# Attention: two groups of heads share one bank of value products, a new order of tiles and visits; the spectral and the swiglu layer in one block

## What was changed

- A stationary side of the value products has 18 columns: V and ones of one group beside nine zeros. Each pair of heads (of an even and of the next odd group) is kept as 27 columns, v 1 | zeros | v 1; an even group takes columns 0 to 17, an odd one 9 to 26. Both groups add into one bank, which is copied, turned and inverted once for two groups.
- The tiles of scores and of maxima come in another order, and the visits stand at other steps. "turn" and the inverse and division come two groups later, "shift" (the maxima into Q) later too.
- The QKV layer copies V in two strided copies, and its V scratch in DRAM is 27/18 as large; the roots share a buffer with the squares.
- The swiglu layer is no block of its own: VectorE, GpSimd and ScalarE take its first four steps after couples 4 to 7 of the spectral layer, TensorE follows behind its last output; it borrows the spectral layer's buffers.

```diff
-SCORE_PAIRS = [(0, (0,), (1,)), (0, (2,), (3,)), (1, (0,), (1,)), (1, (2,), (3,)), (2, (0, 2), (1, 3)), (3, (0, 2), (1, 3))]
-MAX_PAIRS = [(0, (0, 2), (1, 3)), (1, (0, 2), (1, 3)), (2, (0,), (1,)), (2, (2,), (3,)), (3, (0,), (1,)), (3, (2,), (3,))]
+SCORE_PAIRS = [(1, (0,), (1,)), (2, (0, 2), (1, 3)), (0, (0,), (1,)),
+               (0, (2,), (3,)), (3, (0, 2), (1, 3)), (1, (2,), (3,))]
+MAX_PAIRS = [(3, (0,), (1,)), (2, (2,), (3,)), (3, (2,), (3,)),
+             (2, (0,), (1,)), (0, (0, 2), (1, 3)), (1, (0, 2), (1, 3))]
...
+IN_GROUP = [(1, 1, "score", "values", 0), (1, 2, "max_odd", "values", 1), (1, 3, "max", "values", 2),
+            (1, 3, "max", "values", 3), (1, 5, "score", "copy", 0), (2, 0, "max_odd", "invert", 0),
+            (2, 0, "max_odd", "divide", 0), (2, 0, "max_odd", "turn", 0)]
+IN_BATCH = [(1, 0, "max", "copy_shift", 1, 1), (1, 0, "max", "shift", 1, 1), (2, 0, "max", "turn_all", 0, 1),
+            (2, 0, "max_odd", "copy_all", 0, 1), (3, 0, "max", "shift", 0, 0), (3, 0, "max_odd", "copy_shift", 0, 0),
+            (3, 0, "max_odd", "add", 0, 1), (3, 0, "max_odd", "project", 0, 1)]
...
+                for later, step, ahead, kind, n in IN_GROUP:
+                    of, back = (g - later) % GROUPS, int(g < later)
+                    if (step, ahead) == (k, part) and (kind == "values" or of % 2 == 1):
+                        yield kind, of, n, back
...
+            def value_columns(g, j, kt, p):
+
+                at = g % 2 * (HD + 1)
+                return V[:, p, kt, GROUP * (g // 2) + j, at:at + 2 * (HD + 1)]
...
                     for j in range(GROUP):
-                        last = nc.tensor.matmul(pv_bank[32 * j:32 * j + HD + 1, kt * P:T], V[:, p, kt, GROUP * g + j, :], E[g % 2][kt][:, j, :],
-                                                start=(kt == 0), stop=(kt == NT - 1))
+                        last = nc.tensor.matmul(pv_bank[32 * j:32 * j + 2 * (HD + 1), kt * P:T], value_columns(g, j, kt, p), E[g % 2][kt][:, j, :],
+                                                start=(kt == 0 and g % 2 == 0), stop=(kt == NT - 1 and g % 2 == 1))
...
-                nc.vector.tensor_copy(v1[:, p, :, :, 0:HD],
-                                      v_bank[:, :].rearrange("p (t h d) -> p t h d", t=NT, h=HEADS)).then_inc(v1_ready, 1)
+                nc.vector.tensor_copy(pairs[:, :, 0:HD], taken[:, :, 0, :])
+                nc.vector.tensor_copy(pairs[:, :, 2 * (HD + 1):3 * HD + 2], taken[:, :, 1, :]).then_inc(v1_ready, 1)
...
+            swiglu = swiglu_vector(dve)
             for k in range(COUPLES):
                 y_stats(k)
+                if k >= AHEAD:
+                    swiglu.step(k - AHEAD)
+            swiglu.rest(COUPLES - AHEAD)
...
-PHASES = [first_layer, qkv_layer, attention_layer, expert_layer, spectral_layer, swiglu_layer]
+PHASES = [first_layer, qkv_layer, attention_layer, expert_layer, spectral_and_swiglu_layers]
```

More of the change, by code:

```diff
@@ L79, in constant_table, with __init__, step, steps @@
     return c.astype(np.float32)
-def pipeline(eng, depth, *stages, unroll=2, lead=None):
[L86 to L101, removed]
+class Pipeline:
+    def __init__(self, eng, depth, *stages, unroll=2, lead=None):
+        self.eng, self.depth, self.stages, self.unroll = eng, depth, stages, unroll
+        self.lead = lead or -(-(depth + 1) // unroll) * unroll
+    def step(self, step):
+        for s, work in self.stages:
+            if 0 <= step - s < B:
+                work((step - s) // self.unroll, (step - s) % self.unroll)
+    def steps(self, first, last):
+        for step in range(first, last):
+            self.step(step)
+    def rest(self, first=0):
+        self.steps(first, self.lead)
+        if self.lead < B:
+            with self.eng.Fori(0, (B - self.lead) // self.unroll) as i:
+                for n in range(self.unroll):
+                    for s, work in self.stages:
+                        p = (n - s) % self.unroll
+                        work(i + (self.lead + n - s - p) // self.unroll, p)
+        self.steps(B, B + self.depth - 1)
+def pipeline(eng, depth, *stages, unroll=2, lead=None):
+    Pipeline(eng, depth, *stages, unroll=unroll, lead=lead).rest()
 class Linear:
@@ L239, in weight_loads @@
     yield w["skip_w"][:, :], bcast_rows(io["D_skip"])
-    for t in range(NT):
-        yield w["out_b"][:, t * D:(t + 1) * D], bcast_rows(io["WC_b"])
+    yield w["out_b"][:, :], bcast_rows(io["WC_b"])
     yield w["wg"][:, :].bitcast(I32), io["w_gateT"][:, :]
@@ L694, in order_of_work @@
 def order_of_work():
     for g in range(GROUPS):
-        before, back = (g - 1) % GROUPS, int(g == 0)
         for k in range(STEPS):
[L700 to L718, removed]
+            for part in ("score", "max", "max_odd"):
+                yield part, g, k, 0
+                for later, step, ahead, kind, n in IN_GROUP:
+                    of, back = (g - later) % GROUPS, int(g < later)
+                    if (step, ahead) == (k, part) and (kind == "values" or of % 2 == 1):
+                        yield kind, of, n, back
+                for group, step, ahead, kind, n, back in IN_BATCH:
+                    if (group, step, ahead) == (g, k, part):
+                        yield kind, n, 0, back
@@ L721 @@
 SCORE_RING, MAX_RING = 3, 4
 SCORE_SLOTS, MAX_SLOTS = [], []
+IN_SCORE_RING, IN_MAX_RING = ("score", "shift", "turn_all"), ("max", "project", "turn")
 for _kind, _g, _k, _back in order_of_work():
[L724 to L731, removed]
@@ L732 @@
-    if _kind == "project":
-        MAX_SLOTS += [("project", 0, 0, _back)]
+    for _ring, _slots in ((IN_SCORE_RING, SCORE_SLOTS), (IN_MAX_RING, MAX_SLOTS)):
+        if _kind in ("score", "max") and _kind in _ring:
+            _slots += [(_kind, _g, 2 * _k, 0), (_kind, _g, 2 * _k + 1, 0)]
+        elif _kind in _ring:
+            _slots += [(_kind, _g, 0, _back)]
+    if (_kind, _g, _k) == ("project", 0, 0):
+        MAX_SLOTS += [("skipped", 0, 0, 0)] * 1
 assert len(SCORE_SLOTS) % SCORE_RING == 0 and len(MAX_SLOTS) % MAX_RING == 0
@@ L742, in happens @@
         return True
-    if kind in ("max", "max_odd", "shift"):
+    if kind in ("max", "max_odd", "shift", "copy_shift"):
         return 0 <= b + 1 - back < B
@@ L1374, in _, with swiglu_layer, sync_program, vector_program @@
                      (3, lambda i, p: combine(i, p, 2)), (3, lambda i, p: combine(i, p, 3)))
+def swiglu_layer(nc, io, X, ident, minus_half, bank, sb, sem, w, x_ready, banks_taken, spare):
+    HC = HIDDEN // P
+    STAGES = 8
+    wd, wg_parts, wu_parts = w["wd"], w["parts"]["wg"], w["parts"]["wu"]
+    stats, moments = sb("s4_stats", [P, NT, 6]), sb("s4_moments", [P, 2, 2, NT, 2])
+    stats2 = sb("s4_stats2", [P, NT, 6])
+    ve, rstd, offset = (sb(f"s4_{x}", [P, 2, 2, NT]) for x in ("ve", "rstd", "offset"))
+    xl, z = spare["xl"], spare["z"]
+    xT = spare["xT"]
+    x_parts = [sb(f"s4_x_part{n}", [P, 2, T], F32R) for n in range(2)]
+    x_high, x_split = sem("s4_x_high"), sem("s4_x_split")
+    silu, hid = spare["silu"], spare["hid"]
+    var1, rstd1, var2, rstd2 = sem("s4_var1"), sem("s4_rstd1"), sem("s4_var2"), sem("s4_rstd2")
+    xl_ready, turned, xT_ready = sem("s4_xl_ready"), sem("s4_turned"), sem("s4_xT_ready")
+    gate_ready, up_ready, silu_ready = sem("s4_gate_ready"), sem("s4_up_ready"), sem("s4_silu_ready")
+    hid_ready, y_ready = sem("s4_hid_ready"), sem("s4_y_ready")
+    z_ready, added, stored = sem("s4_z_ready"), sem("s4_added"), sem("s4_stored")
+    xT_bank, y_bank, gate_bank, up_bank = bank[0], bank[2:4], bank[4:6], bank[6:8]
+    out_dram = io["out"].rearrange("b (t p) f -> p (b t) f", p=P)
+    def sync_program(sp):
+        with sp.Fori(0, B) as b:
+            sp.wait_ge(added, b + 1)
+            sp.dma_start(out_dram[:, bass.ds(b * NT, NT), :], tiles(X, b)).then_inc(stored, 16)
+        sp.wait_ge(stored, 16 * B)
+    def vector_program(dve):
+        def split_high(i, p):
+            b = 2 * i + p
+            dve.wait_ge(xT_ready, b + 1)
+            dve.wait_ge(up_ready, counted(HC * (b - 1)))
+            keep_high(nc.vector, x_parts[0][:, p, :], xT[:, p, :]).then_inc(x_high, 1)
+        def x_stats(i, p):
+            b = 2 * i + p
+            dve.wait_ge(rstd1, counted(b - 1))
+            if isinstance(b, int):
+                dve.wait_ge(x_ready, COUPLES if b >= STAGES else b // 2 + 1)
+            layer_stats(nc, dve, tiles(X, b), stats, moments[:, p, 0, :, :])
+            nc.vector.tensor_scalar(ve[:, p, 0, :], moments[:, p, 0, :, 1], LN_EPS, None, ALU.add).then_inc(var1, 1)
+        def gate(i, p, c):
+            b = 2 * i + p
+            dve.wait_ge(y_ready, counted(b - 1))
+            dve.wait_ge(silu_ready, HC * b + c + 1)
+            dve.wait_ge(up_ready, HC * b + c + 1)
+            nc.vector.tensor_tensor(hid[:, p, c, :], silu[:, (p + c) % 2, :], up_bank[(p + c) % 2][:, :], ALU.mult).then_inc(hid_ready, 1)
+        def y_stats(i, p):
+            b = 2 * i + p
+            dve.wait_ge(y_ready, b + 1)
```

(105 more changed lines are left out.)

301 lines of the change are left out of this document (95 added, 206 removed).

## What the kernel has to compute

```python
x = x + _layernorm(_L0_attn_ref(_layernorm(x), ...))
x = x + _layernorm(_L0_ffn_ref(_layernorm(x), ...))    # attention and experts
x = x + _layernorm(_L1_attn_ref(_layernorm(x), ...))   # spectral
x = x + _layernorm(_L1_ffn_ref(_layernorm(x), ...))    # swiglu

# attention, inside _L0_ffn_ref: q, k are rms-normed per head
scores = jnp.einsum('bhqd,bhkd->bhqk', q, k) * HD ** (-0.5)
scores = jnp.where(causal[None, None], scores, -jnp.inf)
attn = jax.nn.softmax(scores, axis=-1)
ao = jnp.einsum('bhqk,bhkd->bhqd', attn, v).transpose(0, 2, 1, 3).reshape(B, T, C) @ wo.T
ao = ao.at[:, :, :M].set(0.0)
x = x + ao

# swiglu
gate = jnp.einsum('bsd,hd->bsh', x, wg)
up = jnp.einsum('bsd,hd->bsh', x, wu)
return jnp.einsum('bsh,dh->bsd', jax.nn.silu(gate) * up, wd)
```

## Baseline

| what | value |
|---|---|
| time, median of 3 runs | 1538.79 us (1538.68 to 1541.53) |
| profiled execution: its time, its span | 1540.31 us, 1538.5 us |
| TensorE matmul busy | 1251.6 us, 81% |
| VectorE busy | 1142.8 us, 74% |
| ScalarE busy | 949.9 us, 62% |
| GpSimd busy | 635.2 us, 41% |
| mean granted TensorE clock | 0.914 of full |

### One profiled run, no edit

How to read it: one execution, slowest core, us unless ns; L and a number is a source line. 1 busy time by engine, 2 the same in 40 slices (tenths; PEclk the granted TensorE clock), 3 DMA queues, 4 the chain that set the end, 5 groups by cost and what they waited for, 6 DMA issues and landing times. The chain is left out here.

```text
span 1538.5 us, 35478 instructions
## 1 busy us (share of the span) xinstructions
PE 1251.6 (81%) x10504; PEld 799.2 (52%) x10504; DVE 1142.8 (74%) x3640; ACT 949.9 (62%) x1879; POOL 635.2 (41%) x842
## 2 busy tenths in 40 slices
PE   5747754999999999999996999999999466055996
PEld 3433322444444444444443888888888322035885
DVE  6758766778787887778753688888887758884773
ACT  7847771777777777777674655555555483065663
POOL 6767852333333333333333123223222450075675
PEclk9979995999999999999997999999999778557999
DMA  8003551011111111111100000000000000000011
GB/s 202 14 16 137 183 176 37 32 56 59 61 50 54 57 55 54 50 55 57 56 14 1 1 1 1 1 0 0 0 1 1 1 1 0 1 0 1 28 35 48
DMA packets 49857, 61.51 MB, mean 40 GB/s; under 512 B 6499, under 2 KB 39398, under 8 KB 49766
## 3 DMA queue, kind: packets, MB, share of 16 engines
q1 hardware_dynamic: 49766, 60.41, 12.5%
HBM read 38.12 MB, written 21.50 MB: 39 GB/s over the span
## 5 line engine op out<-in xcount | busy, mean ns | idle before, releaser
L1000 DVE TENSOR_REDUCE a_neg<-bank 128x1 f32<-128x384 f32 (+3 forms) x768 | 421.5, 595 | 111.7 <-PE bank L884 108.6
L973 ACT ACTIVATE a_E<-bank 128x512 f32<-128x512 f32 (+2 forms) x768 | 362.7, 529 | 153.0 <-PE bank L869 145.7
L1041 POOL TENSOR_SCALAR_AFFINE_SELECT a_E<-a_E 128x512 f32<-128x512 f32 x256 | 162.9, 637 | 300.4 <-ACT a_E L973 299.4
L876 PE MATMUL bank<-K,Q 48*128 48x128 bf16 (+3 forms) x1024 | 158.7, 310 | 55.3 <-DVE a_neg L1000 37.9
L925 PE MATMUL bank<-a_E,V 128*9 128x512 f32 (+3 forms) x2048 | 187.3, 438 | 0.1
L869 PE MATMUL bank<-Q,K 51*128 51x512 bf16 (+3 forms) x1024 | 159.8, 306 | 16.2 <-ACT a_E L973 9.0
L869 PEld LDWEIGHTS bank<-Q,K 51*128 51x128 bf16 x1024 | 48.3, 93 | 184.7 <-ACT a_E L973 125.0
L884 PE MATMUL bank<-maskb,identb 64*128 64x128 bf16 x2048 | 140.8, 222 | 0.0
L884 PEld LDWEIGHTS bank<-maskb,identb 64*128 64x128 bf16 x2048 | 107.0, 98 | 36.3 <-issue 2.3
L1214 ACT ACTIVATE e_G<-bank 128x512 f32<-128x512 f32 x112 | 65.4, 598 | 73.6 <-PE bank L1169 73.6
L1184 PEld LDWEIGHTS bank<-down,e_H 128*128 128x128 f32 x768 | 93.1, 191 | 3.9
(11 more groups left out here) (289 smaller groups left out, 2797.4 us busy)
## 6 DMA issues: line engine op xcount, KB each, us to landing
qk_parts<-q_parts SPq DMA_DIRECT2D x16, 768.0 KB, 4.8
Q<-qk_parts SPq DMA_DIRECT2D x64, 96.0 KB
K<-qk_parts SPq DMA_DIRECT2D x64, 96.0 KB
v_ones<-q_v SPq DMA_DIRECT2D x16, 288.0 KB, 5.1
V<-v_ones SPq DMA_DIRECT2D x16, 288.0 KB, 4.9
X<-in_x SPq DMA_DIRECT2D x8, 512.0 KB, 7.1
Q<-qk_parts SPq DMA_DIRECT2D x64, 64.0 KB
K<-qk_parts SPq DMA_DIRECT2D x64, 64.0 KB
```

The source lines that it names most:

```text
L876: return nc.tensor.matmul(bank_of_max(("max", g, 2 * k + x, 0))[:, at:at + wide], Q[rows, mp, h // 2, qt * P:(qt + 1) * P], K[rows, mp, h ...
L973: nc.scalar.activation(E[g % 2][kt][:, heads[0]:heads[-1] + 1:2, :], bank_of_score(("score", g, 2 * k + x, 0))[:, 0:len(heads) * wide].rea ...
L1000: nc.vector.tensor_reduce(out=neg[:, 1 - p, qt, x, pair:pair + nh], in_=bank_of_max(("max", g, 2 * k + x, 0))[:, 0:nh * wide].rearrange("p ...
L1041: nc.gpsimd.affine_select(out=E[g % 2][kt][:, :, 0:P], in_=E[g % 2][kt][:, :, 0:P], compare_op=ALU.is_ge, fill=0.0, base=0, pattern=[[0, G ...
```

## Forecast, written ahead of the run

The prediction took TensorE to bound the attention, 32.3 of 35 us. It summed 1538.8 - 20 - 12 - 10 + 2 to about 1495 and, the order's share being a guess, set 1499 us, range 1478 to 1524.

## Timing with the edit

The kernel now needs 4.3% less time.

The changed kernel took 1474.65 us (median of 4 runs, 1471.32 to 1482.2) against 1538.82 us before: a ratio of 0.957, with a 95% interval of 0.955 to 0.960. The profiled execution has a span of 1469.5 us against 1538.5; it is the fastest of its kernel's runs, so the traces differ by 69 us where the medians differ by 64.

The account below looks back on a forecast made before the run.

Parts of the forecast that it names:

- the boundary: Spectral to swiglu layer: statistics and norms done among couples 4 to 7, first gate product about 10 us sooner.
- two terms in the attention: Attention: two of four turns per batch removed, about 20 us; new order of tiles, 12 us.
- the guess in them: Attention: the new order's share, called a guess, for which 1499 us was set instead of about 1495.
- the order of tiles and visits: Attention: the new order spreads long and short tiles and was expected to bring 12 us in all.
- The matmuls' wait for VectorE to empty a bank of maxima: Attention: TensorE's largest named wait, 1.6 us per batch; half expected back, 12 us in all.
- The turns: Attention: two of four per batch removed at 0.66 us of TensorE each, about 20 us over 16 batches.
- The QKV layer: QKV layer: the copy of V becomes two and its stores grow by half, 2 us added.
- Wide stationary sides: Attention's value products: as many columns streamed as before, only the stationary side wider, so left at their price.
- The forecast way to end slower: Attention: TensorE waits for maxima in Q and banks, 3.5 us per batch or 56 us, about 1553 us; slower 0.08.

## Looking back

### Why the prediction was right in its direction and wrong in its size

The forecast was 1499 us (1478 to 1524) and the kernel took 1474.65 us. The direction and the boundary were right; two terms in the attention were mis-sized, one of them for the wrong reason, and the terms add up to 1498.8 us, not to the 1495 us written there, so nothing was set aside for the guess in them.

**The main cause of the outcome is the attention, 59.6 of the 69 us between the traces, and in it the order of tiles and visits.** With sharing kept, the old order took 1504.4 us and the new one 1474.7 us: 29.7 us. Without sharing it was 37.3 us (1516.1 to 1478.8). I had put 12 us on it. The step that failed: I sized it by TensorE's waits for VectorE to empty a bank of maxima, as the largest named wait of a matmul, and took half. What goes with the order is another wait: with sharing kept and both orders old, the weight loads waited 128.9 us in 400 us for ScalarE to empty banks of scores, in the changed kernel 59.8 us; without sharing it was 118.6 and 55.0 us. The kernel before had 89.0 us of it. I read only the idle time of matmuls, 2.7 us in 35, and took the busy 32.3 us for a floor. It was none: with sharing undone in both, the new order ran the same 420 matmul records of a batch with TensorE busy for 30.6 us instead of 32.4 and idle for 0.8 instead of 1.5. That fewer waits of the loads made the matmuls denser fits all this, but no run changes these waits alone. Nor do the two lists work apart: the new tiles at the old visits gained nothing (1505.2 against 1504.4 us), the new visits with the old tiles 13 us.

**The matmuls' wait for VectorE to empty a bank of maxima went as a whole, not by half, and mostly not by the order.** It came from an empty slot behind three of the four turns in the ring of four banks that the products for the maxima and the turns share, which sent the next products to the two banks just filled. The kernel with sharing, tiles and visits undone and TensorE's repeated waits put back, but with its empty slots elsewhere, took 1521.1 us against 1541.7 us. Between their traces 6.2 us of it lie behind the attention and 13.7 us in it, where the matmuls' waits for VectorE fell by 12.8 us in 400 us, from 20.2 to 7.4 us. No run moves the slots alone. I had not followed the ring in the code, though the slot list is in it and the wait stood in the rows. The weight loads' wait for the same engine stayed, 25.1 us before and 27.1 us in the changed kernel.

**The turns: forecast 20 us, measured some 4 to 12.** The work went as forecast, 11 turns in 164 us where 18 stood. But undoing the sharing alone, with the loop's code lying where it is not reloaded, cost 4.2 us in the new order, which is not clear of noise, and 11.7 us in the old one. I had let each 0.66 us of a turn pass in full because TensorE is busy 32.3 of 35 us. Why so little does in the new order is open: the changed kernel's matmuls wait 11.4 us for the transfer of the maxima into Q, but with that visit moved forward, the wait down to 4.1 us and the clock at 1.00 from 300 to 740 us it took 1475.1 us, the same.

**The pruned waits were not in the sum.** The change also drops waits of TensorE for a semaphore that a wait beside them covers. Putting them back cost 5.0 us (1516.1 to 1521.1), but only 0.07 us per batch in the attention's steady part; what they cost by themselves is open.

**The boundary: forecast 10 us, measured 7.8.** The mechanism is as forecast, statistics and norms of the swiglu layer under couples 4 to 7. These slow VectorE: the product of y and skip of one couple starts 6.3 to 6.5 us after that of the one before (1301.41, 1307.73, 1314.22, 1320.54), where it was 4.8 us (1363.23, 1368.05).

**The QKV layer: forecast 2 us, measured 2.6.** The first row maximum starts at 242.1 us against 239.5; in seven other kernels with the same QKV layer it starts at 241.2 to 244.1 us, so one trace gives the size only roughly. The copies of V are two of 0.41 us where one took 0.68.

**Wide stationary sides cost next to nothing,** as forecast: a value product of 512 columns takes 599 against 595 ns. The Trainium skill, page "TensorEngine Tiling (Array Packing)", Tiling Modes, divides the array into four tiles of 32 columns that work in parallel. The trace agrees: eight such products of the changed kernel take 1.05 us together, and 18 columns fit in a tile as nine did.

**The forecast way to end slower was seen but small.** It had TensorE wait 3.5 us per batch, 56 us in all, for maxima that come late into Q and for banks. The maxima do come late, and TensorE waits up to 1.7 us for them, 11.5 us in the whole attention. The stretch with the longest of these waits, between its neighbours (stretch; busy of PE, PEld, DVE, ACT, POOL; granted clock, DMA share, GB/s):

```profile
340.00:344.00 4.00, 3.01 (x58) 1.80 (x54) 3.68 (x8) 2.59 (x7) 1.89 (x3) 1.00 0.57 142
344.00:348.00 4.00, 3.33 (x20) 1.76 (x24) 1.57 (x3) 1.88 (x4) 1.25 (x7) 0.59 0.22 74
348.00:352.00 4.00, 4.00 (x62) 1.53 (x56) 2.79 (x6) 2.79 (x6) 0.64 (x1) 0.99 0.25 77
```

After 1.66 us of stillness TensorE's granted clock is 0.59, so mostly at the 1.2 GHz level, and then back at 2.4 GHz. The Trainium skill, page "TensorE: Matmul & The Clock Gate", Part 1, says that the clock is taken down after idling and given back with activity; this stretch agrees.

### What to carry to other kernels

Where TensorE goes round a ring of banks that another engine empties, write out which bank each visit takes: an empty or an extra slot can send the next product to a bank just filled, and the profile shows it as a short wait right behind that visit. In a stage where TensorE is 90% busy, read the waits of its weight loads too, do not take its busy time for a floor, and size a new order and a removed instruction by experiments of both alone and together; here the parts were worth 12 and 37 us alone and 41 together. Before you believe what an undone part costs, compare the instruction packets on the page: a kernel whose loop is reloaded in each pass is slower for that reason alone.

### What the runs showed of the hardware that was not expected

- A loop of some 1900 TensorE instructions was reloaded in each of its passes in two kernels (88 and 89 instruction packets on the page) and not in the nine others (42 or 43), one of which had a longer loop. In both of them, moving its start by 61 or 81 instructions, through waits that were already met, ended the reloads and gave 26 us and 14 us (1542.3 to 1516.1 and 1492.8 to 1478.8). That the place decides was shown for these two; what about a place makes it good was not tried.
- The visible stops of a reload sum to less than that: in the kernel with sharing alone undone, five of 2.25 to 2.65 us between 300 and 700 us, 12.4 us in all. Its mean granted clock there was 0.97, with padding 1.00. In the kernel with sharing, tiles and visits undone, the five stops were 1.8 to 2.3 us long, the clock behind each was 0.54 to 0.80 over 4 us, and the batches with a stop took 4.4 to 5.5 us longer than the others.
- Busy time of TensorE is no fixed sum of its matmuls: at a clock of 1.00, 420 records per batch were 32.4 us of busy time in one order and 30.6 us in another.
